# The place of the fourth foreign mix among the four parts of the own projection

## What was changed

Mix 3 moves behind all four own parts on TensorE. On ScalarE and VectorE the key weight's split moves ahead of the own parts' copies and splits, the copies of round 3 behind them, and the query weight's split behind those.

```diff
 # VectorE
         rows_out(2)
-        own_rest(0)
-        rows_out(3)
         split_low(1, "wkvl")
         scales()
-        for o in range(1, 3):
+        for o in range(KC):
             own_rest(o)
+        rows_out(3)
         split_low(2, "wql")
-        own_rest(3)
 # TensorE
             lora(x2_own[o][:], o)
-            if o == 0:
+            if o == KC - 1:
                 mix(3)
 # ScalarE
         rows_out(2)
-        x2_own_out(0)
+        split_high(1, "wkvh")
+        for o in range(KC):
+            x2_own_out(o)
         rows_out(3)
-        split_high(1, "wkvh")
-        for o in range(1, 3):
-            x2_own_out(o)
         split_high(2, "wqh")
-        x2_own_out(3)
```

## What the kernel has to compute

```python
# layer 0, per sequence: a 64x64 mix of the channels ("mix" in the kernel)
x = x + einsum('bct,bcd->bdt', x, weights[conditions])
# layer 1 ("base" and "lora" in the kernel)
base = einsum('bsi,oi->bso', x, W_base)
z = einsum('bsj,brj->bsr', einsum('bsi,ji->bsj', x, Wt), A[adapter_idx])
x = x + base + einsum('bso,po->bsp', einsum('bsr,bor->bso', z, B_w[adapter_idx]), Wp) * scaling
# layer 2, its first lines (keys, values and queries)
q, k, v = x @ Wq.T, x @ Wk.T, x @ Wv.T
```

## The kernel as it stood

| what | value |
| --- | --- |
| time, median of 3 runs | 258.73 us (258.49 to 259.31) |
| the profiled execution's own time | 259.75 us |
| span of its slowest core (7) | 258.0 us |
| TensorE busy, core 7 | 213.8 us (83%) |
| VectorE / ScalarE / GpSimd busy, core 7 | 145.4 / 91.3 / 78.8 us |
| one part of the own projection (part 1, 14 matmuls) | 3.3 us (73.60 to 76.93) |
| own keys 0 and 1 and own queries 0 (36 matmuls, the last 12 from 95.12 to 97.86) | 2.7 us per 12 |
| last busy row of a round 3 scatter ends | 83.02 us |
| TensorE busy from 98 to 138 us | 39.6 of 40 us |

### Its profile

How to read it: one execution, slowest core, us unless ns; L and a number is a source line. 1 busy time by engine, 2 the same in 40 slices (tenths; PEclk the granted TensorE clock), 3 DMA queues, 4 the chain that set the end, 5 groups by cost and what they waited for, 6 DMA issues and landing times.

```text
span 258.0 us, 3612 instructions; the slowest of 8 cores (244.5 to 258.0 us)
## 1 busy us (share of the span) xinstructions
PE 213.8 (83%) x1249; PEld 161.1 (62%) x1249; DVE 145.4 (56%) x444; ACT 91.3 (35%) x211; POOL 78.8 (31%) x81
## 2 busy tenths in 40 slices
PE   0659977780599399999999929798999999999885
PEld 0443843350267288788888727675985888588673
DVE  4972895510335446968277386799596566453020
ACT  1200504200342444333133465565554545342210
POOL 2605720084348201732065377023331310000000
PEclk9995999995589978888888866888888888888887
DMA  6997999478015797687756067403312220100101
GB/s 157 304 317 276 291 321 216 187 219 273 13 36 164 183 292 309 175 288 193 239 190 252 37 177 218 117 8 101 107 32 78 78 77 0 41 3 0 43 1 48
DMA packets 10892, 39.10 MB, mean 152 GB/s; under 512 B 2770, under 2 KB 3622, under 8 KB 7956
## 3 DMA queue, kind: packets, MB, share of 16 engines
q0 software_dynamic: 5808, 19.46, 26.8%
q1 hardware_dynamic: 4818, 19.02, 22.5%
q10 hardware_dynamic: 242, 0.32, 0.4%
HBM read 29.17 MB, written 13.93 MB: 167 GB/s over the span
## 4 chain that ended last, share of the span: by engine, by line
PE 46%; DMA 24%; DVE 11%; issue 8%; ACT 5%; POOL 4%; SPq 1%; POOLq 1%; DVEq 0%
PE bank L294 9%; PE bank L1359 7%; PE bank L884 6%; DMA ltri<-in_ltri 5%; DMA xg<-in_x_rows,gather_idx 5%; PE bank L1346 4%; DMA listed<-stage,list_idx 4%; PE bank L1298 4%; DMA listed<-in_pad 3%; PE bank L1380 3%; DMA attn_kvt<-blocks,row_idx 3%; PE bank L1311 3%; PE bank L875 3%; DMA raw<-in_wqt 2%; POOL attn_kvt L1286 2%
## 5 line engine op out<-in xcount | busy, mean ns | idle before, releaser
L1286 POOL DMA_INDIRECT attn_kvt<-blocks,row_idx x24 | 24.5, 1020 | 39.5 <-PE bank L1346 31.1
L875 PE MATMUL bank<-xg,blocks 32*128 32x512 f32 x128 | 17.5, 692 | 13.4 <-DVE stage L580 13.4
L782 POOL DMA_INDIRECT listed<-stage,list_idx x16 | 19.2, 1199 | 29.7 <-DMA listed<-in_pad 17.0
L1468 ACT ACTIVATE attn_prob<-attn_prob,attn_low 128x336 f32<-128x336 f32 x32 | 18.2, 571 | 22.3 <-DVE attn_low L1566 22.3
L1566 DVE CUSTOM_DVE_ANT_0 attn_prob<-bank,attn_mask 128x336 f32<-128x336 f32 x32 | 14.9, 504 | 14.4 <-PE bank L1311 14.1
L875 PEld LDWEIGHTS bank<-xg,blocks 32*128 32x128 f32 x128 | 7.8, 218 | 22.3 <-issue 22.3
L1359 PE MATMUL bank<-attn_ot,wo 128*128 128x128 f32 x128 | 18.6, 310 | 1.2 <-issue 0.9
L1359 PEld LDWEIGHTS bank<-attn_ot,wo 128*128 128x128 f32 x128 | 17.6, 223 | 2.0 <-issue 1.9
L1298 PE MATMUL bank<-ident,attn_prob 128*112 128x128 f32 x96 | 18.8, 312 | 0.0
L580 DVE COPY stage<-bank 128x512 f32<-128x512 f32 x8 | 5.2, 686 | 22.9 <-DMA listed<-stage,list_idx 13.1
L1346 PE MATMUL bank<-attn_pt,attn_kvt 112*64 112x128 f32 x192 | 16.1, 313 | 0.2 <-ACT attn_pt L1457 0.2
(11 more groups left out here) (265 smaller groups left out, 504.3 us busy)
## 6 DMA issues: line engine op xcount, KB each, us to landing
blocks<-fetch SPq DMA_DIRECT2D x8, 672.0 KB
listed<-in_pad SPq DMA_DIRECT2D x1, 1032.0 KB, 8.8
xn<-listed SPq DMA_DIRECT2D x4, 258.0 KB, 9.0
wt<-in_wt SPq DMA_DIRECT2D x1, 1024.0 KB, 8.5
x_own<-in_x_rows SPq DMA_DIRECT2D x1, 1024.0 KB, 13.4
wpt<-in_wpt SPq DMA_DIRECT2D x1, 1024.0 KB, 15.7
raw<-in_wbt SPq DMA_DIRECT2D x1, 1024.0 KB, 17.2
raw<-in_wkvt SPq DMA_DIRECT2D x1, 1024.0 KB, 7.2
```

Of the source, the lines that this page charges most:

```text
L782: pool.indirect_dma_start(dram["listed"], bass.IndirectOffsetOnAxis(ap=m["list_idx"][:, n:n + 1], axis=0), m["stage"][:, n % STAGED, :], None,
L875: mm = pe.matmul(banks[s][:], m["blocks"][rows, g, u].rearrange("p h d -> p (h d)"), m["xg"][rows, g, D * u:D * u + D], start=(u == 0), st ...
L1286: pool.indirect_dma_start(kvt[row % QUAD][0:CP, c].rearrange("p k g d -> p (k g d)"), None, by_position, bass.IndirectOffsetOnAxis(ap=s["r ...
L1468: sc.activation(p, p, ACT.Exp, bias=low[:, b % 2, g:g + 1], scale=-1.0, accum_out=rsum[:, b % 2, g:g + 1]).then_inc(exped, 1)
```

## A guess before measuring

TensorE was taken to set the pace from the foreign rows on, which hang on mix 3. Mix 3 10 us later, chain 1.5 us shorter, rows near 104: 258.7 + 6 = 264.7 us, range 260.8 to 268.0.

## Measured

The edit cost 4.5% of the run time.

The changed kernel takes 270.08 us (median of 4 runs, 268.38 to 270.62) against 258.61 us (255.76 to 259.31) for the kernel before in the same session: 11.5 us slower, ratio 1.045 with a 95% interval of 1.036 to 1.055. The forecast was 264.7 us with a range of 260.8 to 268.0. The direction held, and the time lies above the range.

A forecast was written before the change was run, and what follows sets the result against it.

The forecast's parts named there:

- only own part 1 fits into TensorE's wait ahead of mix 3: TensorE's 10.31 us wait for round 2's copies: of the moved own parts only part 1, 3.3 us, can go in.
- the third of the four own parts (part 2) starts near 73 us: Part 2 needs part 0's split, behind round 2's copies (to 66.9), the key weight's two splits and the scales: about 73.
- parts 2 and 3 take 6.6 us and mix 3, warm, 3.7 us: TensorE ahead of mix 3: parts 2 and 3 take 6.6 us; mix 3 then takes about 3.7 us instead of 6.4.
- mix 3 ends 10 us later: On TensorE, mix 3 starts near 80 us instead of 67.27 and ends near 83.7, 10 us later.
- TensorE gains and has the own queries done near 92 us, so that it idles 12 us: Query weight loaded about 8 us sooner, 3.93 us wait gone: own queries end near 92, not 97.86; about 12 us idle.
- the chain behind mix 3 (scatters, read back) shrinks by 1.5 us with less traffic beside it: From mix 3's end to the foreign rows' landing: 1.5 us shorter, so they land near 104 us.
- the rest is later by what the first foreign row is (104 - 97.86, about 6 us): From the foreign rows on: rows landing near 104 instead of use at 97.86 make everything after about 6 us later.
- the cache fetches, queued behind round 3's scatters, move by as much and hide nothing: Cache fetches share a queue behind round 3's scatters, so they move as much as the rest, about 6 us, hiding nothing.

## Review

### Why the prediction was right in direction and too small in size

The main cause of the measured 11.5 us: mix 3 ends about 15 us later (median over the cores 87.7 instead of 72.8 us), and the loss reaches the end by two chains of nearly the same length that both stand behind round 3's scatters: TensorE's work on the foreign rows that are read back, and GpSimd's cache fetches, whose stores must be done before keys can be scattered. With mix 3 alone put back behind the first own part, and the key weight's split left in its new place, the kernel took 256.7 us beside 258.6 for the kernel before. With mix 3 left late and both chains freed from it (own keys 2 and 3 ahead of the foreign rows, cache fetches 2 and 3 ahead of round 3's scatters) it took 260.5 us beside 257.0, a loss of 3.4 us. Freeing only TensorE left a loss of 11.1 us (269.7), freeing only the fetches one of 11.4 us (268.5), or 3.8% by the ratio, where the change lost 4.5%. So each chain alone is enough to hold most of the loss on the slowest core. On the first die, whose clock was not lowered, the middle core took 264.9 us with the change, 263.6 with only TensorE freed, 259.1 with only the fetches freed and 255.6 with both freed, against 251 to 252 before: there TensorE's chain alone holds 7.7 us.

Point by point:

- That only own part 1 fits into TensorE's wait ahead of mix 3: right. With mix 3 behind part 1 the kernel took 256.3 us and the wait shrank by that part's 3.2 us.
- That the third of the four own parts (part 2) starts near 73 us: it was 74.68 us on core 7. Round 2's copies came 2.0 us later (67.81 instead of 65.83), since round 0's scatters landed later. The key weight's split and part 0's behind them were priced rightly: 6.87 us measured, about 7.2 forecast.
- That parts 2 and 3 take 6.6 us and mix 3, warm, 3.7 us: this term of the sum was mis-sized. They took 9.35 us (74.68 to 84.03) and 4.51 us. The lines of TensorE that follow its 10.69 us of idling in the changed kernel:

```profile
74.68 0.79 PE L882 MATMUL bank<-x1h,wbh 128*128 128x512 f32 x1 [10.69 <-DVE x2l L631]
75.27 0.63 PE L882 MATMUL bank<-x1l,wbh 128*128 128x512 f32 x1
75.69 0.63 PE L882 MATMUL bank<-x1h,wbl 128*128 128x512 f32 x1
...
79.47 0.43 PE L882 MATMUL bank<-x1h,wbl 128*128 128x512 f32 x1
79.73 0.43 PE L888 MATMUL bank<-zs,pbh 128*128 128x512 f32 x1
```

  They start 0.43 us apart at first and 0.26 us apart from 79.47 on: the clock stood at its lower level, 1.2 GHz, after the idle time. Part 2 takes 5.6 us (74.68 to 80.25), not 3.3. Part 3, with no wait ahead of it, takes 3.8 us (80.25 to 84.03): this core's granted clock was 0.81 there, where it had been 1.00 when part 1 took 3.3 us. So the slow start costs 1.8 us, and the granted clock 0.5 us in each part and the 0.8 us of the mix; on the four cores of the first die mix 3 took 3.71 us, as forecast. In the kernel before the same slow start had fallen on mix 3 (6.40 us instead of 3.7); the forecast took it away from mix 3 and forgot that it would fall on part 2. The Trainium skill, "TensorE: Matmul & The Clock Gate", Part 1, gives 426.7 ns from start to start for 512 columns in the cold state; the trace agrees, with 0.42 to 0.43 us.
- That mix 3 ends 10 us later: it was 14.9 us on core 7 (73.67 to 88.54). The 4.9 us by which that is more than forecast are those of the last two points: 1.7 for part 2's start, 2.8 for parts 2 and 3, 0.8 for mix 3, less the 0.4 by which 73 + 6.6 had been rounded up to 80.
- That TensorE gains and has the own queries done near 92 us, so that it idles 12 us: it gained nothing on this core. The query weight's load was issued 5.9 us sooner (73.03 instead of 78.97; 8 were forecast) and the 3.93 us of waiting in the own keys went, but mix 3 ended 14.9 us later, and the own queries were done at 98.2 us where the first foreign row had followed them at 97.86 before. It idled 6.72 us and then 1.80 us.
- That the chain behind mix 3 (scatters, read back) shrinks by 1.5 us with less traffic beside it: right in kind. From mix 3's end to the read back's issue it took 10.3 us instead of 12.7, and the first foreign row followed 6.1 us later, where the forecast had counted 9.0; so the chain took 3.8 us less than forecast, 2.9 of them because 9.0 us is the median landing of the four reads and the first row needs only the first. That less traffic is what shortened the rest was not tested. Mix 3 was 4.9 us later than forecast, and the first foreign row came at 104.93 us where 104 was forecast. The two misses all but cancelled, which was luck.
- That the rest is later by what the first foreign row is (104 - 97.86, about 6 us): this step failed. It took the first group of foreign rows for the whole read back. The second group waited another 1.80 us for its own read and came 3.1 us behind the first instead of 0.65, own keys 2 (12 matmuls) ran at 0.43 us a matmul after the idling and took 4.95 us instead of 3.25, and from the first foreign row to the foreign projection it took 14.0 us instead of 9.5 (97.86 to 107.33). So 7.1 us of delay became 11.6 us on core 7, and 8.6 us became 13.9 us in the median of the eight cores (first foreign row 96.2 to 104.8, foreign projection 105.0 to 118.9). The last scatter of foreign keys then came 14.0 us later, and the time, that of the slowest core, 11.5 us. That core 7's own 11.6 is so near to 11.5 is chance: its span grew by 4.5 us only, as before the change its granted clock stayed at 0.81 or under to the end, and after it was 1.00 from 212 us on.
- That the cache fetches, queued behind round 3's scatters, move by as much and hide nothing: right in kind, but not by 6 us. They were issued 14.3 us later (97.58 instead of 83.29) and the first scatter of own keys, behind the last of their stores, came 13.1 us later (143.85 instead of 130.72). They hold most of the loss by themselves, as the kernel with own keys 2 and 3 ahead of the foreign rows shows: its foreign projection started 8.8 us sooner than the changed kernel's (median 110.1 instead of 118.9) and it took 269.7 us. Even with mix 3 back behind the first own part, where the foreign projection started 4.7 us sooner than in the kernel before, the last scatter of foreign keys came no sooner (140.4 against 140.5).

### What to carry to other kernels

Work moved into a wait is free only as far as it is ready then: here one part of three was, and the two others, which needed copies that end together with the wait, pushed the wait's follower back. When the piece that is pushed back feeds a scatter and a read back, follow every queue that stands behind it, not only the engine that will starve, since a repair of one of two equally late chains shows next to nothing in the time. Do this for gains too: a chain that stands ready to be the last one swallows them. Price what follows a wait at the clock that rows just behind such a wait show, and count a group of transfers as arrived when its last one is.

### What the runs showed of the hardware

A granted clock of 0.81 that stays over the whole stretch was not expected. In the profiled execution of the changed kernel all four cores of the second die ran mixes at 4.5 us instead of 3.7 already before the stretch that was changed. Two windows of the changed kernel on core 7 show it, mix 3, and own keys with own queries:

```profile
84.00:88.50 4.50, 4.50 (x34) 1.81 (x33) 0.69 (x1) 1.07 (x2) 0.00 (x0) 0.81 0.01 4
88.50:98.20 9.70, 9.70 (x40) 7.72 (x36) 7.55 (x18) 6.05 (x10) 6.26 (x5) 0.81 0.06 19
```

The columns are the window, its length, the busy time and count of TensorE, its weight loads, VectorE, ScalarE and GpSimd, then the granted clock, the DMA engines' busy share and GB/s. With TensorE busy throughout the granted clock is 0.81 of the upper level, 2.4 GHz, and a matmul of 512 columns starts every 0.26 us; at a granted clock of 1.00, in part 1 of the kernel before, it was every 0.23 us. The Trainium skill, "TensorE: Matmul & The Clock Gate", Part 1, states a cap of 13/16 that takes a whole die once three of its cores run dense matmuls; the 0.81 on four cores of one die agrees. The execution of the kernel before does not: there only two cores of that die had it, from about 98 us on, and the others none. From 118 to 142 us its cores 7 and 4 read:

```profile
118.00:142.00 24.00, 24.00 (x93) 19.96 (x92) 14.76 (x37) 6.29 (x17) 8.56 (x8) 0.81 0.69 228
118.00:142.00 24.00, 23.92 (x105) 19.30 (x104) 15.41 (x41) 7.41 (x19) 8.64 (x9) 1.00 0.68 221
```

So by these rows the cap can hold for two cores of a die alone. It isn't the cause of the loss: the cores of the first die, which did not have it in either profiled execution, took 13.0 us longer (middle span 251.2 before, 264.2 after), and with own keys 2 and 3 ahead of the foreign rows the kernel took 269.7 us, though the four cores of the second die had a mean granted clock of 0.905 to 0.916 in its profiled execution.
